# Moving the first half of each tile's output write from SyncE's DMA queue to GpSimd's, in a fused attention and feed-forward kernel

## The chip, the cores and the metric

One Trainium2 chip; the program runs on its 8 cores, each on its own 1024 tokens, with no exchange between them. The metric is the device time in microseconds of the slowest core. Engines are called by the profile's short names: PE is TensorE, PEld its weight load, DVE VectorE, ACT ScalarE, POOL GpSimd, SP SyncE. SPq and POOLq are the instruction queues of SP and POOL where they issue DMAs.

## The reference, cut to what matters

x is 2 x 4096 tokens of 4096 features, float32. Each token attends within itself: its q, k and v are matrices of 128 positions (d) by heads, and the softmax runs over the 128 x 128 scores of that one token.

```
xn   = layernorm(x)
q    = xn @ Wq (128 x 32 heads);  k, v = xn @ Wk, Wv (128 x 8 heads, repeated 4 times)
s    = q k^T / sqrt(128)          # for each token: 128 x 128, summed over the heads
attn = softmax(s);  o = attn v    # for each token: 128 x 32
ffn  = xn @ W^T + bias + LoRA term chosen by the batch index
out  = x + o + ffn
```

## The kernel before, in words

Each core does five stages. Stage 1 normalises 8 tiles of 128 tokens and transposes them into `xnT`. Stage 2 multiplies 48 slices of weights by all 1024 tokens (q, k, v), and stage 3 transposes q and k and writes them to a DRAM scratch, `qkscr`. Stage 4 multiplies 32 more slices for the feed-forward part and leaves the result in `ffno`. All weight slices (`wsl`) are loaded by POOL's queue.

Stage 5, the attention, is the one that is changed. It runs over 8 tiles (`tt`, 0 to 7) of 128 tokens, each in 4 chunks of 32 tokens (`cki`, 0 to 31). The order on every engine is written out by hand, and engines meet at semaphores.

- SP issues, for each chunk, the loads of `qst` and `kst` from `qkscr` (L722, L724; two buffers each), after PE has done the scores of the chunk two before. After the loads of chunk 3 of tile `tt` (from tile 2 on) it issues `emit_out(tt - 2)`: the write of the first 64 tokens of tile `tt - 2` (L710 waits for DVE, L711 is the DMA). The last two come after its loop. These writes count on semaphores `OD`.
- POOL issues, for each tile, two loads of x into `xasm` (L752, one for 64 tokens each), laid out as d by (token, head). `xasm` has three buffers; the first, `xasm_e`, lies apart, is free before stage 5, and so is loaded early. From tile 3 on the loads first wait (L749, L750) for both halves of the output of tile `tt - 3` to have landed, since they reuse its buffer. Then POOL issues `emit_out1(tt - 2)` (L735, L736): the write of the last 64 tokens of tile `tt - 2`, counted on `OG`.
- PE does the scores (L777) and, for each token, the attention output and its denominator (L794, L797). ACT does the exponentials (L816).
- DVE scales the results of every 16 tokens (L828, L833), and at the end of a tile adds `tmpa_full` and `ffno` to `xasm` in place (L845, L851), the first half of the tile, then the second. It waits for both x loads of that tile first. `vmark_half0[tt]` is DVE's count when the first half is done, `vmark_tile[tt]` when both are.

Every load or write of half a tile is 1 MB in pieces of 128 bytes on the DRAM side (32 heads of float32).

Of the kernel before, what the change touches and what calls it, by code (L numbers as in the profile page):

```python
# [16 lines left out]
P = 128  # L17
TPC = 1024
NT = TPC // P
# [14 lines left out]
def build(taps=DEBUG_TAPS, phases=5):  # L34
# [13 lines left out]
    out_d = nc.dram_tensor("out", [TPC, 4096], F32, kind="ExternalOutput").ap()  # L48
# [12 lines left out]
    with ExitStack() as ctx:  # L61
# [37 lines left out]
        OD = [S(ctx, nc, f"OD{i}") for i in range(3)]  # L99
        OG = [S(ctx, nc, f"OG{i}") for i in range(3)]  # L100
# [4 lines left out]
        VEC = S(ctx, nc, "VEC")  # L105
# [12 lines left out]
        @block.gpsimd  # L118
        def _(g):
            g.dma_start(out=id_sb[:], in_=id_d).then_inc(GQ.h, 16)  # L120
            g.dma_start(out=bq_sb[:], in_=bq_d).then_inc(GQ.h, 16)
            g.dma_start(out=bk_sb[:], in_=bk_d).then_inc(GQ.h, 16)
            g.dma_start(out=bv_sb[:], in_=bv_d).then_inc(GQ.h, 16)
            g.dma_start(out=fb_sb[:], in_=fb_d).then_inc(GQ.h, 16)
            g.dma_start(out=lsi_sb[:], in_=lsi_d).then_inc(GQ.h, 16)
            g.dma_start(out=bsel_sb[:], in_=bsel_d).then_inc(GQ.h, 16)
            GQ.n += 7 * 16
            for ft in range(2):
                g.dma_start(out=wsl[ft][:].rearrange("p (c f) -> p c f", f=P),
                            in_=wall[ft].rearrange("(c p) f -> p c f", p=P))\  # L130
                    .then_inc(WQ[ft].h, 16)
                WQ[ft].n += 16
# [529 lines left out]
        vmark_half0 = {}  # L662
# [16 lines left out]
            return 32 * (tt // 3 + 1)  # L679

        def od_mark(tt):
            return 16 * (tt // 3 + 1)

        with ExitStack() as p5ctx:
            def p5sb(n_, s_):
# [4 lines left out]
            xasm = [xasm_e] + [  # L690
                p5ctx.enter_context(nc.sbuf_tensor(f"xasm{i}", [P, P * 32], F32, side="right"))
                for i in range(1, 3)]
# [8 lines left out]
            @block.sync  # L701
            def _(sy):
                sy.wait_ge(BO[0].h, 8 * 16)
                sy.wait_ge(BO[1].h, 8 * 16)
                sy.wait_ge(SCA.h, p4_sca_end)
                if taps:
                    sy.wait_ge(SQ.h, tap_xnT_sq)

                def emit_out(tt):
                    sy.wait_ge(VEC.h, vmark_half0[tt])  # L710
                    sy.dma_start(  # L711
                        out=out_d[tt * P: tt * P + 64, :]
                        .rearrange("t (d h) -> d t h", h=32),
                        in_=xasm[tt % 3][:, 0:2048]
                        .rearrange("d (t h) -> d t h", h=32)).then_inc(OD[tt % 3].h, 16)
                    OD[tt % 3].n += 16

                for cki in range(4 * NT):
                    if cki >= 2:
                        sy.wait_ge(TEN.h, ten_schunk(cki - 2))  # L720
                    t0 = (cki // 4) * P + (cki % 4) * 32
                    sy.dma_start(out=qst[cki % 2][:].rearrange("j (t d) -> j t d", t=32),  # L722
                                 in_=scr5[0:8, t0:t0 + 32, :]).then_inc(QK[cki % 2].h, 16)
                    sy.dma_start(out=kst[cki % 2][:].rearrange("j (t d) -> j t d", t=32),  # L724
                                 in_=scr5[8:16, t0:t0 + 32, :]).then_inc(QK[cki % 2].h, 16)
                    QK[cki % 2].n += 32
                    if cki % 4 == 3 and cki // 4 >= 2:
                        emit_out(cki // 4 - 2)
                emit_out(NT - 2)
                emit_out(NT - 1)  # L730

            @block.gpsimd
            def _(g):
                def emit_out1(ttE):
                    g.wait_ge(VEC.h, vmark_tile[ttE])  # L735
                    g.dma_start(  # L736
                        out=out_d[ttE * P + 64:(ttE + 1) * P, :]
                        .rearrange("t (d h) -> d t h", h=32),
                        in_=xasm[ttE % 3][:, 2048:4096]
                        .rearrange("d (t h) -> d t h", h=32)).then_inc(OG[ttE % 3].h, 16)  # L740
                    OG[ttE % 3].n += 16

                if taps:
                    g.wait_ge(SQ.h, tap_xnT_sq)
                for tt in range(NT):
                    if tt == 1:
                        g.wait_ge(SCA.h, p4_sca_end)
                    if tt >= 3:
                        g.wait_ge(OD[tt % 3].h, od_mark(tt - 3))  # L749
                        g.wait_ge(OG[tt % 3].h, od_mark(tt - 3))  # L750
                    for hf in range(2):
                        g.dma_start(  # L752
                            out=xasm[tt % 3][:, hf * 2048:(hf + 1) * 2048]
                            .rearrange("d (t h) -> d t h", h=32),
                            in_=x_in[tt * P + hf * 64: tt * P + (hf + 1) * 64, :]
                            .rearrange("t (d h) -> d t h", h=32)).then_inc(XS[tt % 3].h, 16)
                        XS[tt % 3].n += 16
                    if tt >= 2:
                        emit_out1(tt - 2)
                emit_out1(NT - 2)  # L760
                emit_out1(NT - 1)
# [163 lines left out]
```

## Time and profile before

| | us |
|---|---|
| median of 3 runs | 1686.91 (1684.45 to 1687.95) |
| the profiled execution | 1678.96 |
| its span, slowest core (core 2) | 1677.4 |
| spans of the 8 cores | 1666.7 to 1677.4 |
| stage 5 begins on SP (first load of qst) | 1334.1 |
| last matmul of stage 5 ends, about | 1617 |

The span is from the first to the last instruction of a core. Times in the rows are counted from the span's start. A DMA instruction's own duration on POOL is the time that POOL spends on issuing it; the transfer lands later. In brackets behind it stands the idle time of the engine before it and what ended that. "issue" is idle time for which the profile shows no semaphore that came last.

### The profile page before, as it was taken

How to read it: one execution, taken by the hardware profiler on the slowest of the kernel's cores; microseconds unless marked ns; L12 is line 12 of the kernel's file. 1: busy time of each engine (PE TensorE's matmuls, PEld its weight loads, DVE VectorE, ACT ScalarE, POOL GpSimd, SP SyncE). 2: the span in 40 equal slices, each digit the busy share in tenths (PEclk: the TensorE clock that was granted, in tenths of full speed). 3: DMA queues.
4: the chain of work that ended last, by engine and by line, in shares of the span. 5: the costliest groups of instructions: out<-in, count | busy, mean ns of one | idle time of the engine just before them, and what ended most of it. 6: DMA issues, size and time to landing. Idle time of an engine off the chain costs nothing.

```text
span 1677.4 us, 20157 instructions; the slowest of 8 cores (1666.7 to 1677.4 us)
## 1 busy us (share of the span) xinstructions
PE 1380.7 (82%) x8600; PEld 689.9 (41%) x8705; DVE 260.9 (16%) x260; ACT 498.1 (30%) x496; POOL 264.9 (16%) x135
## 2 busy tenths in 40 slices
PE   1227899999999999999869999999999778676630
PEld 0113344444444444444334444444444356554420
DVE  6893200000000000000000000000000044544222
ACT  2553001100111033333333333333333356454420
POOL 6441111111111111111001111111101211111111
PEclk9999999999999999999969999999999855555555
DMA  9320977777777777777547777677777776988787
GB/s 227 139 86 9 86 76 76 76 77 77 78 77 78 77 79 77 79 77 79 66 88 75 76 75 71 69 71 69 74 75 76 89 98 82 117 116 109 102 123 100
DMA packets 440470, 144.76 MB, mean 86 GB/s; under 512 B 433136, under 2 KB 433168, under 8 KB 439312
## 3 DMA queue, kind: packets, MB, share of 16 engines
q0 software_dynamic: 340032, 109.92, 61.8%
q1 hardware_dynamic: 100352, 33.56, 10.8%
q8 instruction: 71, 1.16, 0.3%
q14 instruction: 15, 0.12, 0.0%
HBM read 207.20 MB, written 20.97 MB: 136 GB/s over the span
## 4 chain that ended last, share of the span: by engine, by line
PE 70%; issue 12%; DMA 8%; DVE 4%; ACT 2%; POOL 2%; POOLq 0%; SPq 0%; ACTq 0%; DVEq 0%
PE qk_ps L426 39%; PE f_ps L610 26%; DMA out<-xasm 3%; PE s_ps L777 2%; DMA out<-xasm_e 1%; DVE lnst L227 1%; DMA qkscr<-tsb 1%; DVE lnst L216 1%; DMA wsl<-wall 1%; PE f_ps L615 1%; POOL xasm L752 1%; ACT ebf L816 1%; DVE lnst L212 1%; DMA kst<-qkscr 1%; PE xa_ps L441 1%
## 5 line engine op out<-in xcount | busy, mean ns | idle before, releaser
L426 PE MATMUL qk_ps<-xnT,wsl 128*128 128x512 bf16 x3010 | 663.2, 380 | 8.8 <-DMA wsl<-wall 4.0
L426 PEld LDWEIGHTS qk_ps<-xnT,wsl 128*128 128x128 bf16 x3072 | 301.1, 98 | 370.2 <-issue 10.5
L610 PE MATMUL f_ps<-xnT,wsl 128*128 128x512 bf16 x2005 | 446.2, 380 | 4.8 <-ACT tsb L550 2.4
L610 PEld LDWEIGHTS f_ps<-xnT,wsl 128*128 128x128 bf16 x2048 | 198.1, 98 | 250.6 <-issue 17.3
L642 ACT ACTIVATE ffno<-f_ps,fb_sb 128x512 f16<-128x512 f32 x64 | 152.5, 2629 | 299.0 <-PE f_ps L615 299.0
L828 DVE RECIPROCAL rdb<-b_ps 128x16 f32<-128x16 f32 x64 | 16.1, 252 | 1260.5 <-PE b_ps L797 1260.5
L777 PE MATMUL s_ps<-qst,kst 8*128 8x128 bf16 x1024 | 135.7, 298 | 84.8 <-DMA kst<-qkscr 45.4
L816 ACT ACTIVATE ebf<-s_ps 128x512 bf16<-128x512 f32 x256 | 139.8, 595 | 134.0 <-PE s_ps L777 133.5
L379 POOL DMA_DIRECT2D wsl<-wall x46 | 77.2, 1679 | 588.8 <-PE qk_ps L426 563.5
L465 ACT ACTIVATE qsks<-qk_ps,bqss 128x512 bf16<-128x512 f32 x16 | 36.8, 2536 | 372.2 <-PE qk_ps L426 372.2
L777 PEld LDWEIGHTS s_ps<-qst,kst 8*128 8x128 bf16 x1024 | 90.6, 125 | 122.9 <-issue 109.6
L593 POOL DMA_DIRECT2D wsl<-wall x32 | 53.6, 1676 | 458.9 <-PE f_ps L615 434.6
L283 PE MATMUL tr_ps<-id_sb,xn 128*128 128x128 bf16 x256 | 33.8, 302 | 109.5 <-ACT xn L258 100.3
L283 PEld LDWEIGHTS tr_ps<-id_sb,xn 128*128 128x128 bf16 x256 | 22.9, 130 | 120.1 <-issue 116.8
L794 PE MATMUL a_ps<-vall,ebf 128*128 128x32 bf16 x1024 | 59.8, 188 | 9.4 <-DVE tmpa_full L833 9.4
L199 POOL TENSOR_TENSOR sqscr<-xt 128x2048 f32<-128x2048 f32 x16 | 57.2, 3599 | 54.7 <-DVE lnst L212 51.1
L794 PEld LDWEIGHTS a_ps<-vall,ebf 128*128 128x128 bf16 x1024 | 56.3, 104 | 16.3 <-issue 16.3
L481 ACT ACTIVATE vall<-qk_ps,bv_sb 128x512 bf16<-128x512 f32 x16 | 38.2, 2634 | 72.4 <-PE qk_ps L426 72.4
L797 PE MATMUL b_ps<-vall,ebf 128*128 128x1 bf16 x1024 | 58.4, 165 | 0.5 <-issue 0.5
L481 ACT ACTIVATE qsks<-qk_ps,bk_sb 128x512 bf16<-128x512 f32 x16 | 36.7, 2531 | 73.8 <-PE qk_ps L426 73.8
L797 PEld LDWEIGHTS b_ps<-vall,ebf 128*128 128x128 bf16 x1024 | 56.7, 104 | 0.0
L752 POOL DMA_DIRECT2D xasm<-x_in x10 | 27.5, 2753 | 124.1 <-issue 44.9
(70 smaller groups left out, 463.9 us busy)
## 6 DMA issues: line engine op xcount, KB each, us to landing
wsl<-wall POOLq DMA_DIRECT2D x80, 1024.0 KB, 10.0
xt<-x_in SPq DMA_DIRECT2D x8, 2048.0 KB, 10.3
xasm<-x_in POOLq DMA_DIRECT2D x10, 1024.0 KB, 13.7
xasm_e<-x_in POOLq DMA_DIRECT2D x6, 1024.0 KB, 13.8
out<-xasm SPq DMA_DIRECT2D x5, 1024.0 KB, 16.6
out<-xasm POOLq DMA_DIRECT2D x5, 1024.0 KB, 15.9
qkscr<-tsb SPq DMA_DIRECT2D x16, 256.0 KB, 2.7
out<-xasm_e POOLq DMA_DIRECT2D x3, 1024.0 KB, 14.6
```

Of the source, the lines that this page charges most:

```text
L199: g.tensor_tensor(sq2[h][:], xt[tt % 3][:, h * 2048:(h + 1) * 2048], xt[tt % 3][:, h * 2048:(h + 1) * 2048], ALU.mult).then_inc(PL.h, 1)
L283: tr = t.transpose(tr_ps[b4 % 2][:, c * P:(c + 1) * P], xnt_[tt % 2][:, cc * P:(cc + 1) * P], id_sb[:])
L379: g.dma_start(out=wsl[ft % 2][:].rearrange("p (c f) -> p c f", f=P), in_=wall[ft].rearrange("(c p) f -> p c f", p=P))\
L426: mm = t.matmul(qk_ps[bank + half][:], wsl[ft % 2][:, c * P:(c + 1) * P], xnT[:, c * TPC + half * 512: c * TPC + (half + 1) * 512], start= ...
L481: s.activation(dst, qk_ps[bank + half][:], AF.Identity, bias=bias).then_inc(SCA.h, 1)
L593: g.dma_start(out=wsl[ft % 2][:].rearrange("p (c f) -> p c f", f=P), in_=wall[ft].rearrange("(c p) f -> p c f", p=P))\
L610: t.matmul(f_ps[bank + half][:], wsl[ft % 2][:, c * P:(c + 1) * P], xnT[:, c * TPC + half * 512: c * TPC + (half + 1) * 512], start=(c == ...
L642: s.activation(fv[:, half * 512:(half + 1) * 512, hh], f_ps[bank + half][:], AF.Identity, bias=fb_sb[:, hh:hh + 1]).then_inc(SCA.h, 1)
L777: mm = t.matmul(s_ps[gidx % 2][:, k4 * P:(k4 + 1) * P], kst[cki % 2][:, ts * P:(ts + 1) * P], qst[cki % 2][:, ts * P:(ts + 1) * P], start= ...
L794: t.matmul(a_ps[vs % 2][:, (ts % 16) * 32:(ts % 16) * 32 + 32], ebf[cki % 2][:, ts * P:(ts + 1) * P], vrep, start=True, stop=True)
L797: mmb = t.matmul(b_ps[vs % 2][:, ts % 16:ts % 16 + 1], ebf[cki % 2][:, ts * P:(ts + 1) * P], vall[:, tok * 9 + 8:tok * 9 + 9], start=True, ...
L816: s.activation(ebf[cki % 2][:, g * 512:(g + 1) * 512], s_ps[gidx % 2][:], AF.Exp).then_inc(SCA.h, 1)
```

## The change

The write of a tile's first half is taken out of SP's stream and put into POOL's, just ahead of the write of the second half. Both now count on `OG`, so `od_mark` counts 32 for a tile, and POOL's load of tile `tt` waits for `OG` alone. SP's stream in stage 5 holds only the loads of `qst` and `kst`. The bytes moved and their layout are the same.

```
         def od_mark(tt):
-            return 16 * (tt // 3 + 1)
+            return 32 * (tt // 3 + 1)
...
-                def emit_out(tt):
-                    sy.wait_ge(VEC.h, vmark_half0[tt])
-                    sy.dma_start(
-                        out=out_d[tt * P: tt * P + 64, :]
-                        .rearrange("t (d h) -> d t h", h=32),
-                        in_=xasm[tt % 3][:, 0:2048]
-                        .rearrange("d (t h) -> d t h", h=32)).then_inc(OD[tt % 3].h, 16)
-                    OD[tt % 3].n += 16
...
-                    if cki % 4 == 3 and cki // 4 >= 2:
-                        emit_out(cki // 4 - 2)
-                emit_out(NT - 2)
-                emit_out(NT - 1)
...
                 def emit_out1(ttE):
+                    g.wait_ge(VEC.h, vmark_half0[ttE])
+                    g.dma_start(
+                        out=out_d[ttE * P: ttE * P + 64, :]
+                        .rearrange("t (d h) -> d t h", h=32),
+                        in_=xasm[ttE % 3][:, 0:2048]
+                        .rearrange("d (t h) -> d t h", h=32)).then_inc(OG[ttE % 3].h, 16)
                     g.wait_ge(VEC.h, vmark_tile[ttE])
...
-                    OG[ttE % 3].n += 16
+                    OG[ttE % 3].n += 32
...
                     if tt >= 3:
-                        g.wait_ge(OD[tt % 3].h, od_mark(tt - 3))
                         g.wait_ge(OG[tt % 3].h, od_mark(tt - 3))
```

## Rows read from the trace of the kernel before

**Rows 1.** The page: its heading, and the chain that ended last, by engine.

```profile
span 1677.4 us, 20157 instructions; the slowest of 8 cores (1666.7 to 1677.4 us)
...
PE 70%; issue 12%; DMA 8%; DVE 4%; ACT 2%; POOL 2%; POOLq 0%; SPq 0%; ACTq 0%; DVEq 0%
```

**Rows 2.** Chain of waits that ended last, stage 5 (start, duration, what).

```profile
1411.83 1.08 PE s_ps L777 x8
...
1413.74 9.74 DMA out<-xasm_e
...
1424.21 2.76 POOL xasm_e L752
1426.96 11.51 issue
```

**Rows 3.** POOL's timeline in stage 5: start, us, engine, line, operation.

```profile
1300.85 1.67 POOL L593 DMA_DIRECT2D wsl<-wall  x1 [12.63 <-PE f_ps L615]
1302.52 2.76 POOL L752 DMA_DIRECT2D xasm_e<-x_in  x1
1318.08 2.76 POOL L752 DMA_DIRECT2D xasm_e<-x_in  x1 [12.80 <-issue]
1334.66 2.75 POOL L752 DMA_DIRECT2D xasm<-x_in  x1 [13.82 <-ACT ffno L642]
1349.13 2.76 POOL L752 DMA_DIRECT2D xasm<-x_in  x1 [11.72 <-issue]
...
1375.24 2.76 POOL L752 DMA_DIRECT2D xasm<-x_in  x1 [10.06 <-issue]
1389.40 2.76 POOL L736 DMA_DIRECT2D out<-xasm_e  x1 [11.40 <-issue]
1424.21 2.76 POOL L752 DMA_DIRECT2D xasm_e<-x_in  x1 [32.05 <-DMA out<-xasm_e]
...
1497.14 2.76 POOL L736 DMA_DIRECT2D out<-xasm  x1 [11.64 <-issue]
1512.25 2.76 POOL L752 DMA_DIRECT2D xasm<-x_in  x1 [12.35 <-DMA out<-xasm]
...
1541.22 2.77 POOL L736 DMA_DIRECT2D out<-xasm_e  x1 [12.45 <-issue]
1556.81 2.75 POOL L752 DMA_DIRECT2D xasm_e<-x_in  x1 [12.82 <-DMA out<-xasm_e]
...
1608.55 2.76 POOL L752 DMA_DIRECT2D xasm<-x_in  x1 [16.63 <-DMA out<-xasm]
1623.89 2.75 POOL L752 DMA_DIRECT2D xasm<-x_in  x1 [12.58 <-issue]
1635.64 2.77 POOL L736 DMA_DIRECT2D out<-xasm  x1 [9.00 <-issue]
1651.86 2.76 POOL L736 DMA_DIRECT2D out<-xasm_e  x1 [13.45 <-issue]
1664.59 2.76 POOL L736 DMA_DIRECT2D out<-xasm  x1 [9.97 <-issue]
```

**Rows 4.** DVE's timeline: last addition of tile 0, first and last of tile 7.

```profile
1380.45 2.29 DVE L851 TENSOR_TENSOR xasm_e<-xasm_e,ffno 128x2048 f32<-128x2048 f32 x1
...
1635.50 2.29 DVE L845 TENSOR_TENSOR xasm<-xasm,tmpa_full 128x2048 f32<-128x2048 f32 x1 [18.37 <-DMA xasm<-x_in]
...
1642.68 2.29 DVE L851 TENSOR_TENSOR xasm<-xasm,ffno 128x2048 f32<-128x2048 f32 x1
```

**Rows 5.** Who waited for whom from 1300 us on: total, times, longest.

```profile
PE s_ps L777 <- DMA kst<-qkscr: 45.4, 9, 9.9
```

**Rows 6.** Windows: engines' busy time, then PE clock, share of the DMA engines, GB/s.

```profile
1349.00:1362.00 13.00, 10.89 (x184) 8.34 (x183) 2.69 (x7) 7.87 (x15) 2.76 (x1) 0.50 0.67 97
1414.00:1424.00 10.00, 8.37 (x138) 6.62 (x135) 3.56 (x8) 5.49 (x11) 0.00 (x0) 0.50 1.04 132
```

**Rows 7.** SP's timeline: its last DMA.

```profile
1640.26 0.37 SPq L711 DMA_DIRECT2D out<-xasm  x1
```

## The prediction, made before the changed kernel was run

> **What bounds the kernel now.** I read the page first. Its heading gives a span of 1677.4 us, and 70% of its chain that ended last is PE [rows 1], the matmuls of stages 2 and 4. The change touches none of these, so I went on to the chain in order of time, from the place where stage 5 writes its first output. PE's scores stand there for the last time at 1411.83. From 1413.74 on the chain is SP's first output write, 9.74 us to landing, and then POOL's queue alone: a load of x, 11.5 us of "issue", and so on to the end [rows 2]. So for the last 264 us of the span the path runs along POOL's queue.
>
> POOL's own timeline shows how that queue moves [rows 3]. The loads of tiles 1 and 2 and the first output behind them have no semaphore to wait for: the first output's condition, DVE's last addition of tile 0, was met at about 1382.7 [rows 4]. Yet the five start 54.74 us apart (1334.66 to 1389.40), 13.69 us each, of which POOL is busy for 2.75. Outputs behind one another do the same: 1635.64, 1651.86 and 1664.59, though DVE had been done since 1645.0 [rows 3, 4]. The next 1 MB transfer of this form begins about when the one before it lands. The queue holds one of them at a time, reads and writes alike. The DMA engines are not full during this: one load alone in its window keeps them at a share of 0.67 and 97 GB/s, while SP's output without a POOL transfer beside it reaches 1.04 and 132 GB/s [rows 6]. POOL's queue is therefore a line of places of about 13 to 15 us, and SP's transfers run beside it.
>
> Where POOL must wait for an output to land before a load, the output's place is a little longer: 1497.14 to 1512.25 is 15.11 us, 1541.22 to 1556.81 is 15.59, mean 15.35. At the end, with no traffic of PE's chunks, places are shorter: 11.75 us for a load (1623.89 to 1635.64), 12.73 for an output (1651.86 to 1664.59), and 12.8 from the last output's start to the end of the span [rows 1, 3].
>
> The four tile periods from tile 3's first load to tile 7's take 1608.55 - 1424.21 = 184.3 us, 46.1 each, for three places in POOL's line [rows 3]. DVE waits 18.37 us for the loads of tile 7 [rows 4], so the compute engines are ahead of POOL's line.
>
> **What the change does, part by part.**
>
> *SP's stream.* Eight output writes leave it. The loads of `qst` and `kst` no longer stand behind 1 MB of output in one queue. PE's waits for them, 45.4 us in nine pieces [rows 5], can shrink. Worth on the end: nothing, since the path is POOL's line, which PE and DVE already wait for. Were that line out of the way, this would be a gain of up to those 45 us.
>
> *The first wait.* SP issues tile 0's first half only at 1413.74, behind the loads of the twelfth chunk, and POOL's load of tile 3 has stood idle for 32.05 us behind it, to 1424.21 [rows 2, 3]. After the change POOL issues that half at 1389.40, as its condition is long met, and the second half one place later. With traffic beside both, I take 15.35 for each, and the first load of tile 3 starts at 1389.40 + 2 x 15.35 = 1420.1. The hole is filled by the new transfer: a gain of 4.1 us only.
>
> *The periods of tiles 3 to 6.* Now four places stand in a line: load, load, output, output, and the next load waits for the last to land. Before, the fourth ran beside them. For a load's place I take 13.3 us, between 13.69 with full chunk traffic and 11.75 with none, nearer to the first since the chunks go on, only thinner. For output to output, 14.0, between 15.35 and 12.73. For output to load, 14.7, nearer to 15.35 which it is. The period is 13.3 + 13.3 + 14.0 + 14.7 = 55.3 us against 46.1. Tile 7's first load starts at 1420.1 + 4 x 55.3 = 1641.3 (before 1608.55). Part of the relief from SP's outputs is in these values: periods now hold places stretched by them, as 1608.55 to 1623.89, 15.34 us [rows 3].
>
> *The end.* Two loads, 2 x 13.3, bring the first half of tile 5's output to 1667.9. Tile 7's loads have landed by then, and DVE's additions take 1645.0 - 1635.5 = 9.5 us [rows 4], done at 1677.4, long before tile 7's turn; they stay hidden unless the outputs of tiles 5 and 6 took under 10 us together. Six outputs stand in a line where three stood, and SP's last write, at 1640.26, no longer runs beside them [rows 7]. Five places of 12.73 and 12.8 to the end: 1667.9 + 63.7 + 12.8 = 1744.4.
>
> That is 26 places from 1389.40 (2 + 16 + 2 + 5 + 1), where POOL had 18 transfers from there. The sum: -4.1 for the first wait, +36.8 for four periods (4 x 9.2), and +34.3 behind tile 7's first load (103.1 against 68.85): +67.0 us on the span of 1677.4. On the profiled execution's own time, 1678.96, it gives 1746; the median of the runs is 1686.91, 8 us above that execution, and with the same difference it is 1754. POOL's eight new issues of 2.76 us each lie within the places.
>
> Eight places more at 12.73 to 15.35 would be 102 to 123 us. The forecast is smaller because holes (the 32.05 us and the waits for landings that are slower beside SP's writes) are used up.
>
> *The bounds.* Low: 10 loads at 11.75 and 16 outputs at 12.73 are 321 us, an end at 1711, +33. High: 10 loads at 14.47, the longest of the undisturbed (1334.66 to 1349.13), and 16 outputs at 15.59 are 394 us, an end at 1783, +106. Neither end is likely for all 26; PE's chunks run on through most of the stretch but thinner.
>
> A rule of the Trainium skill speaks against this forecast (DMA: Bandwidth & Descriptors, section "Issuing engines are not separate DMA queues"): DMAs of all issuing engines share the same 16 DMA engines, and spreading them saves only the issue time. By it the move would cost no more than POOL's issues, the rival just below. The rows above disagree as far as transfers of this form on POOL's queue go: their engines were a third idle.
>
> **The rivals.**
>
> *1: one queue is as good as two.* The new half costs POOL its 2.76 us of issue, and the next transfer starts at once, so that everything else keeps its times. For it: a weight load was followed by a load of x after 1.67 us (1300.85, 1302.52), so POOL's queue can hold two transfers of some form. Against it: the very next load waited to 1318.08, and so did every pair of 1 MB pieces of this form behind it, outputs too [rows 3]. The time: tile 3's load starts at 1389.40 + 2.76 + 15.35 = 1407.5, 16.7 earlier; seven more issues put back 19.3; +2.6 us, a median of 1690.
>
> *2: as 1, and the places also lose the stretch from SP's writes: faster.* The period is 13.3 + 13.3 + 2.76 + 15.35 = 44.7; 1407.5 + 4 x 44.7 + 26.6 = 1612.9; three pairs of 2.76 + 12.73 come to 46.5; the end at 1659.4, -18 us, a median of 1669. It decides where an added half-output costs POOL less than 2.76 + 18/8 = 5.0 us in place of 13 to 15. For it speaks that bytes moved are the same and the engines have room; against it, the same rows as against 1.
>
> *3: outputs in a row are slow.* 1635.64 to 1651.86 is 16.22 us, and I have put that down to SP's write at 1640.26 beside it. If it is instead what two writes to DRAM behind each other cost, 16 outputs at 16.22 and 10 loads at 14.47 make 404 us, +116, a median of 1803. Against it: the next pair takes 12.73.
>
> **How the numbers follow.** The forecast has 0.85, rival 1 has 0.04, rival 2 has 0.06, rival 3 has 0.05. Differences of 0.2% (3.4 us) are about what a measurement of this kernel can tell. Slower is 0.85 + 0.05 = 0.90, same 0.04, faster 0.06. The predicted median is 1754. The range runs from 1726 to 1786 (+39 to +99): it takes in nearly all between the bounds of +33 and +106, leaves out the two rivals below and the third, and with them no more than 2 in 10.
>
> **What would show it.** Right: POOL's timeline with outputs in pairs, 13 to 15 us from start to start; about 55 us from one tile's first load to the next one's; tile 3's first load at about 1420 and tile 7's at 1641; DVE's last addition of tile 7 at about 1677 and six outputs in a row at the end, the last starting at about 1731; SP with no output; PE's last matmul later, with waits for DVE in place of those for `kst`. Wrong: pairs of outputs 3 us apart (rivals 1 and 2), or places that shrink to 12 us and less once SP's writes are gone, which would put the end under 1711.

## The result, and the profile after

The changed kernel takes 1745.81 us (median of 9 runs) against 1685.97 for the kernel before (10 runs): 1.0355 times as long, 95% interval 1.0333 to 1.0377, or +59.8 us. In some executions the cores of a die run slower whatever the kernel; the ratio and its interval leave these out, the medians don't. The profiled execution took 1745.8 us, the one of before 1678.96.

The page of the changed kernel, its heading and the chain by engine, which answer to [rows 1]:

```profile
span 1744.1 us, 20257 instructions; the slowest of 8 cores (1729.2 to 1744.1 us)
...
PE 65%; issue 18%; DMA 7%; POOL 4%; DVE 4%; ACT 1%; POOLq 0%; DVEq 0%; ACTq 0%; SPq 0%
```

"issue" has grown from 12% of the span to 18%, which is from about 200 to about 310 us. PE's busy time in the page is nearly the same (1380.7 us, now 1389.2, with 105 more of its matmuls recorded). The slowest core is now core 3; before it was core 2, whose span went from 1677.4 to 1739.5.

POOL's timeline in stage 5 of the changed kernel, on core 3, to be laid beside [rows 3]. L725 is the moved write, L731 the second half's, L746 the loads:

```profile
1377.58 2.76 POOL L746 DMA_DIRECT2D xasm<-x_in  x1 [10.76 <-issue]
1392.15 2.76 POOL L725 DMA_DIRECT2D out<-xasm_e  x1 [11.80 <-issue]
1407.10 2.77 POOL L731 DMA_DIRECT2D out<-xasm_e  x1 [12.19 <-issue]
1422.27 2.76 POOL L746 DMA_DIRECT2D xasm_e<-x_in  x1 [12.41 <-DMA out<-xasm_e]
...
1630.76 2.77 POOL L731 DMA_DIRECT2D out<-xasm  x1 [9.91 <-issue]
1644.51 2.75 POOL L746 DMA_DIRECT2D xasm<-x_in  x1 [10.98 <-DMA out<-xasm]
1656.28 2.76 POOL L746 DMA_DIRECT2D xasm<-x_in  x1 [9.02 <-issue]
1668.06 2.76 POOL L725 DMA_DIRECT2D out<-xasm  x1 [9.02 <-issue]
1680.75 2.77 POOL L731 DMA_DIRECT2D out<-xasm  x1 [9.94 <-issue]
...
1731.42 2.76 POOL L731 DMA_DIRECT2D out<-xasm  x1 [9.92 <-issue]
```

The writes stand in pairs, 12.7 to 15 us from start to start, and none 3 us behind another. Six of them run in a row at the end. From tile 3's first load to tile 7's it is 222.2 us, 55.6 for each tile against 46.1.

The waits of the compute engines, from 1300 us on, to be laid beside [rows 5], and DVE's last addition of tile 7, beside [rows 4]:

```profile
PE a_ps L788 <- DVE tmpa_full L827: 68.3, 3, 26.7
DVE xasm L839 <- DMA xasm<-x_in: 65.5, 3, 24.8
...
PE s_ps L771 <- DMA kst<-qkscr: 15.2, 2, 9.9
```

```profile
1675.10 2.29 DVE L845 TENSOR_TENSOR xasm<-xasm,ffno 128x2048 f32<-128x2048 f32 x1
```

The first two of these in the kernel before were:

```profile
PE a_ps L794 <- DVE tmpa_full L833: 9.4, 1, 9.4
DVE xasm L845 <- DMA xasm<-x_in: 24.5, 2, 18.4
```

PE's waits for kst did fall, from 45.4 us to 15.2. That bought nothing: DVE now waits for late x, and PE behind it for DVE.

What happens inside a place (the time from one transfer's start on POOL to the next one's) shows in the DMA engines' share and rate over 1680 to 1744 us, five writes and nothing else, in 40 slices of 1.6 us:

```profile
DMA  0049999300599982006999820079998200899971
GB/s 0 0 61 138 120 125 128 82 0 0 74 136 120 125 123 77 0 0 90 125 125 125 123 67 0 0 102 123 125 125 120 59 0 0 113 123 125 125 123 46
```

The DMA engines are full at about 125 GB/s for some 8 us (1 MB in pieces of 128 bytes), and then empty for about 3 us, the time of POOL's next issue, with slow edges. At that rate 1 MB takes 8.4 us, so a third of every place of 12.7 us is not transfer.

### The profile page after: what moved, and what is told of

Its sections match the earlier page's. It is cut to its first block, busy times and chain, and to the rows that moved or that the text cites. A ratio compares the mean times of both kernels' runs of the same rounds, so it can differ in the third digit from the quotient of the medians.

```text
span 1744.1 us, 20257 instructions; the slowest of 8 cores (1729.2 to 1744.1 us)
## 1 busy us (share of the span) xinstructions
PE 1389.2 (80%) x8705; PEld 690.5 (40%) x8705; DVE 260.5 (15%) x260; ACT 498.2 (29%) x496; POOL 287.0 (16%) x143
## 4 chain that ended last, share of the span: by engine, by line
PE 65%; issue 18%; DMA 7%; POOL 4%; DVE 4%; ACT 1%; POOLq 0%; DVEq 0%; ACTq 0%; SPq 0%
PE qk_ps L426 37%; PE f_ps L610 26%; DMA out<-xasm 2%; DMA out<-xasm_e 2%; POOL xasm L746 2%; DVE lnst L227 1%; POOL out L725 1%; DMA qkscr<-tsb 1%; DVE lnst L216 1%; DMA wsl<-wall 1%; PE f_ps L615 1%; DVE lnst L212 1%; PE xa_ps L441 1%; POOL xasm_e L746 1%; DVE lnst L220 1%
## 5 line engine op out<-in xcount | busy, mean ns | idle before, releaser
L426 PEld LDWEIGHTS qk_ps<-xnT,wsl 128*128 128x128 bf16 x3072 | 301.3, 98 | 370.1 <-issue 10.3
L746 POOL DMA_DIRECT2D xasm<-x_in x10 | 27.6, 2756 | 114.9 <-issue 66.9
## 6 DMA issues: line engine op xcount, KB each, us to landing
xasm_e<-x_in POOLq DMA_DIRECT2D x6, 1024.0 KB, 12.9
```

The source lines that it names most:

```text
L426: mm = t.matmul(qk_ps[bank + half][:], wsl[ft % 2][:, c * P:(c + 1) * P], xnT[:, c * TPC + half * 512: c * TPC + (half + 1) * 512], start= ...
L746: g.dma_start(out=xasm[tt % 3][:, hf * 2048:(hf + 1) * 2048] .rearrange("d (t h) -> d t h", h=32), in_=x_in[tt * P + hf * 64: tt * P + (hf ...
```

## Experiments

Each is told against the kernel before, run on the same chip beside it. The theory: POOL's queue is a line of places, because a second transfer of this size isn't let in beside the first. The main rivals: the transfers themselves are the bound, so the queue doesn't matter; or POOL's wait for SP's late first write was hidden behind other work anyway, so that ending it is worth nothing.

**1. All writes on SP.** The kernel before, with both halves in `emit_out`, at the same points of SP's stream, and none on POOL.

```
+                    sy.wait_ge(VEC.h, vmark_tile[tt])
+                    sy.dma_start(out=out_d[tt * P + 64:(tt + 1) * P, :] ..., in_=xasm[tt % 3][:, 2048:4096] ...)
...
-                    if tt >= 2:
-                        emit_out1(tt - 2)
-                emit_out1(NT - 2)
-                emit_out1(NT - 1)
```

> Theory (POOL's queue is a line in which only one 1 MB transfer of 128-byte pieces is under way, about 12 to 15 us a place): from 1389 us on POOL has only the ten loads of x, so its line can't set the end any more; PE's 28.5 us a tile, the writes and PE's waits for kst behind them do. I expect a median of 1640 to 1680 us, about 1665, and POOL idle for tens of us before the loads of tiles 3 to 7. Rival (a write is as dear on one queue as on another, since all run on the same DMA engines): the same time as the kernel before, within 4 us.

1669.95 us, ratio 0.9911 (0.9876 to 0.9946). With the same bytes in the same layout the kernel takes 76 us less than the changed one. POOL's timeline has the hole that was expected before tile 3's loads, and SP's timeline shows the pace of its own queue at the end, where writes are issued as fast as it takes them:

```profile
1438.38 2.75 POOL L748 DMA_DIRECT2D xasm_e<-x_in  x1 [57.08 <-DMA out<-xasm_e]
```

```profile
1639.58 7.03 SPq L717 DMA_DIRECT2D out<-xasm_e  x1
1646.69 7.12 SPq L711 DMA_DIRECT2D out<-xasm  x1
1653.90 7.14 SPq L717 DMA_DIRECT2D out<-xasm  x1
```

A write takes 7.2 us from start to start there, against 12.7 on POOL's queue.

**2. The first halves not written at all.** This leaves out 8 MB of a core's 16 MB of output (the expectation says 4 MB, which is too little).

```
-                    if cki % 4 == 3 and cki // 4 >= 2:
-                        emit_out(cki // 4 - 2)
-                emit_out(NT - 2)
-                emit_out(NT - 1)
...
-                        g.wait_ge(OD[tt % 3].h, od_mark(tt - 3))
```

> The writes of the first halves are left out (4 MB of the output is not written), all else as in the kernel before. This prices what those writes cost beside POOL's line. Theory: no wait for SP's late write, three places a tile of 13.3, 13.3 and 14.7 us, and three outputs behind the last loads: end of the span at about 1635, -43 us against the kernel before. The changed kernel then is these places plus eight more of 12.7 to 15 us. Rival (SP's writes took DMA time from POOL's places and the late write was hidden anyway): the places stay at 13 to 15 and so does the end, within 10 us of the kernel before.

1644.10 us, ratio 0.9758 (0.9713 to 0.9803), about -41 us. POOL's timeline, the places of tile 3 and of the end:

```profile
1393.03 2.76 POOL L723 DMA_DIRECT2D out<-xasm_e  x1 [10.72 <-issue]
1408.42 2.76 POOL L738 DMA_DIRECT2D xasm_e<-x_in  x1 [12.63 <-DMA out<-xasm_e]
...
1579.09 2.76 POOL L738 DMA_DIRECT2D xasm<-x_in  x1 [10.26 <-DMA out<-xasm]
...
1628.31 2.76 POOL L723 DMA_DIRECT2D out<-xasm  x1 [9.90 <-issue]
```

The period is (1579.09 - 1408.42) / 4 = 42.7 us for three places. The changed kernel's 55.6 is this and 12.9 more, one place. So SP's writes cost the kernel before about 41 us in all, by the late first one and by stretched places, and on POOL's queue they cost 41 + 60 = 101 us: eight places of 12.6. With SP's write gone the place of 16.22 us in [rows 3] (1635.64 to 1651.86) is 12.66 us (1602.98 to 1615.64).

**3. The first half written one tile earlier, still by SP.**

```
-                    if cki % 4 == 3 and cki // 4 >= 2:
-                        emit_out(cki // 4 - 2)
-                emit_out(NT - 2)
+                    if cki % 4 == 2 and cki // 4 >= 1:
+                        emit_out(cki // 4 - 1)
                 emit_out(NT - 1)
```

> The kernel before with one thing moved: SP issues a tile's first half-write about one tile earlier (behind the loads of chunk 2 of the next tile). It gives the benefit of the change, no hole of 32 us before tile 3's loads, without its cost. Theory: tile 3's first load at about 1407 in place of 1424, three places a tile as before, a median of about 1662. Rival (the hole was hidden behind compute, or the early writes take from POOL's places what they free): within 5 us of the kernel before.

1665.81 us, ratio 0.9897 (0.9877 to 0.9917), -17 to -18 us. In POOL's timeline the hole of 32.05 us [rows 3] is now 12.38:

```profile
1406.65 2.76 POOL L751 DMA_DIRECT2D xasm_e<-x_in  x1 [12.38 <-DMA out<-xasm_e]
...
1590.05 2.76 POOL L751 DMA_DIRECT2D xasm<-x_in  x1 [11.81 <-DMA out<-xasm]
```

The period stays at (1590.05 - 1406.65) / 4 = 45.9 us, as before. So the hole was not hidden: on core 2 the time from POOL's first write to tile 3's first load falls from 34.8 to 15.9 us, once, and the median falls by nearly as much. The change reached for the same gain with places that cost more.

**4. Loads in long rows.** The changed kernel with x loaded with its tokens on the partitions, in rows of 8 KB, so that its output's values are not the reference's.

```
-                            out=xasm[tt % 3][:, hf * 2048:(hf + 1) * 2048].rearrange("d (t h) -> d t h", h=32),
-                            in_=x_in[tt * P + hf * 64: tt * P + (hf + 1) * 64, :].rearrange("t (d h) -> d t h", h=32))
+                            out=xasm[tt % 3][:, hf * 2048:(hf + 1) * 2048],
+                            in_=x_in[tt * P:(tt + 1) * P, hf * 2048:(hf + 1) * 2048])
```

> The changed kernel with x loaded in rows of 8 KB, tokens on the partitions, so that the output's values are not the reference's; bytes and number of DMAs are the same. If a place is set by the number of 128-byte pieces, the loads almost leave the line (places of 3 to 5 us), 16 outputs stay in it, and the median falls to about 1630 us, 115 under the changed kernel. If a place is set by bytes or is a fixed time for each DMA on this queue, the loads still take 12 to 14 us each and the time stays at about 1746.

1627.37 us, ratio 0.9657 (0.9624 to 0.9691), 118 us under the changed kernel. POOL's timeline:

```profile
1414.59 1.11 POOL L746 DMA_DIRECT2D xasm_e<-x_in  x2 [11.79 <-DMA out<-xasm_e]
1415.75 2.78 POOL L725 DMA_DIRECT2D out<-xasm  x1
1431.46 2.78 POOL L731 DMA_DIRECT2D out<-xasm  x1 [12.94 <-issue]
```

Both loads (1 MB each, 0.55 us to issue) and the write behind them are issued within 4 us; the next write waits. The number of pieces sets a place, not the bytes and not the DMA as such.

Pieces are counted here from the layout in the kernel, one for each run of 128 bytes. The profile counts packets, which are something else on POOL's queue: five writes are 1360 packets there (1680 to 1744 us of the changed kernel), 272 each, while three on SP's queue are 24537 (1639 to 1661 us of experiment 1). Packets are not what fills the queue: the two loads and the write that stand in it together here are 560 packets (1414 to 1431 us), more than the 544 of two writes, which never do.

**5. Writes of 60 of 64 tokens.** The changed kernel, both writes shortened, so that 8 of every 128 tokens are not written.

```
-                        out=out_d[ttE * P: ttE * P + 64, :]
+                        out=out_d[ttE * P: ttE * P + 60, :]
...
-                        out=out_d[ttE * P + 64:(ttE + 1) * P, :]
+                        out=out_d[ttE * P + 64: ttE * P + 124, :]
```

> The changed kernel whose 16 writes carry 60 of their 64 tokens (7680 pieces of 128 bytes in place of 8192; 8 of every 128 tokens are not written). Theory of room: two of 8192 pieces don't stand in POOL's queue together, but 4096 and 8192 do, and three of 4096 do and a fourth doesn't; so the room is between 12288 and 16384 pieces, and if it lies near the top, 7680 + 7680 fit. Then the second write of a pair is issued about 3 us behind the first, six writes at the end run with no gap at about 8 us each in place of 12.7, and the median falls to about 1676, 70 us under the changed kernel. Rival (the queue waits for the landing of each large transfer): only the transfer itself gets 6% shorter, 0.5 us a write, and the median is about 1738.

1645.49 us, ratio 0.9773 (0.9746 to 0.9800), 100 us under the changed kernel, for 6% fewer bytes written. More than I expected: not only pairs of writes stand in the queue together, a load of 8192 pieces and a write of 7680 do too. POOL's timeline:

```profile
1461.55 2.76 POOL L746 DMA_DIRECT2D xasm<-x_in  x1 [11.10 <-issue]
1464.31 2.62 POOL L725 DMA_DIRECT2D out<-xasm  x1
1473.47 2.63 POOL L731 DMA_DIRECT2D out<-xasm  x1 [6.54 <-issue]
1486.85 2.76 POOL L746 DMA_DIRECT2D xasm<-x_in  x1 [10.74 <-DMA out<-xasm]
...
1606.15 2.62 POOL L725 DMA_DIRECT2D out<-xasm_e  x1 [9.79 <-issue]
1608.76 2.62 POOL L731 DMA_DIRECT2D out<-xasm_e  x1
1626.35 2.63 POOL L725 DMA_DIRECT2D out<-xasm  x1 [14.97 <-issue]
```

15872 pieces stand together, 16384 never did. The rival's 0.5 us a write falls. One part of the theory came out too good: I expected about 8 us a write for the six at the end. They take 10.3 (1584.75 to the end of the span at 1646.6), since the DMA engines stood empty ahead of each of the last two pairs.

**6. 1 MB cut into two, the whole output written.** The changed kernel with `for qr in range(4)` and 32 tokens in each load and write on POOL, marks raised to match.

> The changed kernel with each 1 MB transfer of stage 5 on POOL cut into two of 512 KB (4096 pieces of 128 bytes each). If what keeps the next transfer back is room for pieces (a weight load of 4096 pieces and a load of 8192 stood in the queue together, two of 8192 never did), two or three of these are under way at once, the time from the last piece to landing is hidden, and 1 MB takes about 10.5 us in place of 12.7 to 14: a median near 1670, 75 us under the changed kernel. Rival (the queue takes one transfer at a time whatever its size): every cut adds its own start and landing, and the median is 1746 or up to 40 us above.

1674.70 us, ratio 0.9933 (0.9909 to 0.9957), 71 us under the changed kernel. POOL's timeline:

```profile
1593.13 5.05 POOL L741 DMA_DIRECT2D xasm<-x_in  x3 [6.10 <-DMA out<-xasm]
1607.67 1.68 POOL L741 DMA_DIRECT2D xasm<-x_in  x1 [9.49 <-issue]
```

Three of 4096 pieces go in at once (12288), the fourth, which would make 16384, waits. That is the same bound as in experiment 5, from transfers of another size.

**7. 62, 62 and 4 tokens.** As experiment 6, with the cuts `((0, 62), (62, 124), (124, 128))`.

> The changed kernel, complete, with each tile's loads and writes on POOL cut into 62, 62 and 4 tokens (7936, 7936 and 512 pieces) in place of 64 and 64. Theory: two of these fit in the queue's room (7680 + 8192 did), so that only the waits for landed writes before a load leave the DMA engines empty. About 8.4 us for each MB at 125 GB/s and one gap of 4 to 5 us a tile: a median of 1655 to 1680, 65 to 90 us under the changed kernel, from the same bytes on the same queue and one DMA more for each load and write pair. Rival (the gain with 60 tokens came from the 6% that was not written): within 10 us of 1746.

1700.00 us, ratio 1.0062 (1.0031 to 1.0093): 46 us under the changed kernel, but 20 above the upper end of what I expected. POOL's timeline at the end:

```profile
1653.52 5.38 POOL L726 DMA_DIRECT2D out<-xasm_e  x2
1674.32 0.76 POOL L726 DMA_DIRECT2D out<-xasm_e  x1 [15.42 <-issue]
1675.07 5.38 POOL L726 DMA_DIRECT2D out<-xasm  x2
```

The two large ones go in together, as the theory says. I had overlooked that the third, of 512 pieces, brings the sum to 16384 again, so it is held back, and the next pair behind it. It went in at 1674.32, after both large ones had landed (14.4 and 17.8 us behind their starts, at 1667.9 and 1674.0), not after the first, so the queue ran empty once a pair: 21.6 us for 1 MB twice, against 25.4. The rival, that the 6% of bytes made experiment 5, gives 1736 to 1756 and falls.

**8. All writes on SP, a tile earlier.** Experiment 1 with the two calls one tile earlier, behind chunks 2 and 3:

```
-                    if cki % 4 == 3 and cki // 4 >= 2:
-                        emit_out(cki // 4 - 2)
+                    if cki % 4 >= 2 and cki // 4 >= 1:
+                        emit_out(cki // 4 - 1, cki % 4 - 2)
```

> All writes on SP, the first half of tile t behind the loads of chunk 2 and the second behind those of chunk 3 of tile t + 1. POOL has only loads, and the waits for landed writes are gone from its path. What is left is the DMA engines' own pace, about 8.4 us for each MB on POOL's queue and 7.1 us on SP's in pieces of 128 bytes: 34 us a tile with kst and qst, and PE's waits for kst behind a write. I expect about 1640, 30 us under the run with all writes on SP two tiles late. If lateness of the writes did not matter there, it stays at 1670.

1647.72 us, ratio 0.9778 (0.9754 to 0.9803), 22 us under experiment 1 where I expected 30. Tile 3's first load starts at 1407.71 in place of 1438.38.

**9. Quarters.** Experiment 1 with writes of 32 tokens, one behind each chunk's loads (`if cki >= 6: emit_q((cki - 6) // 4, (cki - 6) % 4)`), and loads of 32 tokens on POOL.

> All writes on SP in quarters of a tile, one behind the loads of each chunk, and the loads of x on POOL in quarters, so that several stand in its queue. From about 1380 us the DMA engines have 10 MB to load (84 us), 16 MB to write (114 us) and qst and kst (about 25 us): 223 us, to 1603, against PE's 28.5 us a tile to about 1567 and a tail of 35 us. I expect a median of 1610 to 1635, the fastest of all.

1632.57 us, ratio 0.9705 (0.9680 to 0.9729). It is complete and beats both kernels, by 3.0% and by 6.5%.

**10. Its qst and kst loads on ACT,** behind each chunk's exponentials.

```
+                        if cki + 2 < 4 * NT:
+                            load_qk(cki + 2)      # qst and kst, issued by ACT
```

> The run with quarters, and the loads of qst and kst issued by ACT behind each chunk's exponentials, so that they no longer stand behind SP's writes; PE waited 28 us for kst there. If those waits set PE's pace, the median falls by 10 to 25 us to about 1612. If the DMA engines themselves are the bound (they were busy 92% of stage 5), or ACT's issues lengthen the chain of scores and exponentials, it stays within 5 us of 1632 or rises.

1626.67 us, ratio 0.9646 (0.9612 to 0.9681), some 6 us under experiment 9, less than the 10 to 25 that I expected. The two intervals just touch, so that even this gain is small against the noise. PE's waits for kst stayed almost as they were, experiment 10 first, then 9:

```profile
PE s_ps L755 <- DMA kst<-qkscr: 25.8, 5, 7.9
```

```profile
PE s_ps L763 <- DMA kst<-qkscr: 28.4, 9, 6.2
```

So standing behind SP's writes in one queue was not their main cause; sharing the DMA engines with them may be, but no run separates that. It has the lowest time of all: 3.5% under the kernel before.

## Why the prediction was right

**The path was POOL's line.** Right. Taking transfers out of it (experiments 1 and 2) or making its loads short (experiment 4) shortened the end, and putting transfers in lengthened it, while PE's gain on kst (30 us less waiting) did nothing.

**One transfer at a time.** Right for these transfers, and the reason is now known more closely: not a rule of one, but room for at least 15872 and under 16384 pieces (experiments 5 to 7). I had taken two halves of 8192 as "one place each" from their spacing alone; the weight load in front of the first load [rows 3] already showed that it was no rule of one transfer. The window of [rows 6] that I read as one load alone also holds loads of qst and kst. The changed kernel has the case without them: from 1680.75 to 1693.44, one write and nothing else, the share is 0.59 and the rate 83 GB/s, so the reading that the engines were a third idle stands.

**The terms.** On core 3, from the first write's start to tile 3's first load: 30.1 us against 30.7 forecast. The period: 55.6 against 55.3; its four kinds of place came to 14.3, 13.3, 13.3 and 14.7 where I had put 13.3, 13.3, 14.0 and 14.7, so errors of +1.0 and -0.7 us nearly cancelled. Behind tile 7's first load: 99.6 against 103.1, as the two last loads took 11.77 us each, with no chunk traffic beside them, where I had kept 13.3. The last five places were 12.65 to 12.69, forecast 12.73. The span came to 1744.1 against 1744.4 forecast, and that this is so close is luck. The sum was made from core 2's rows, and the slowest core is now core 3, whose line started 2.75 us later than core 2's had, which made up for most of the last term. Core 2's span grew to 1739.5, by 62.1 us in place of 67.0: 3.3 us of the difference is the line itself (351.7 us from its first write's start to the end, 355.0 forecast, nearly all of it the two last loads), the rest an earlier start (1387.82). The line itself varies little between cores, 347.8 to 351.9 us.

**The events named.** DVE's last addition ended at 1677.4 (about 1677 forecast), the last write started at 1731.42 (about 1731), and SP wrote nothing.

**The median.** The forecast of 1754 is 8 us above the 1745.8 measured. Two terms were off. The last loads' places were put too high, as above. And the last step carried the 8 us between the profiled execution and the median of before over to after, where the profiled execution lay on the median. The lengthening is 59.8 us between medians and 66.8 between profiled executions, so that the second agrees with the +67.0 of the forecast is luck too.

**The rivals.** The two by which POOL could take the new write at once would need it in the queue beside the write or load ahead. In experiment 5 this happened, with writes 6% smaller, and the time fell by 100 us: the mechanism exists, and at most 512 pieces too many kept it away. A slow pair of writes (rival 3) is not seen: all five distances at the end are 12.7, and in experiment 2, where SP writes nothing, the place that took 16.22 us takes 12.66. So the 16.22 us came from SP's write beside it.

Of the rule of the Trainium skill that spoke against the forecast (DMA: Bandwidth & Descriptors, "Issuing engines are not separate DMA queues"), the part that the choice of engine changes only the issue time did not hold here. The move lengthened the kernel by 59.8 us, and POOL's eight new issues of 2.76 us are only 22. The same page, in "SWDGE vs HWDGE vs iDMA", says that GpSimd appends the descriptors of its DMAs to rings kept in SBUF, while SP's never touch these. By that, room that counts pieces is what one would look for, and experiments 4 to 7 agree.

**What stays open.** When room comes free. In experiment 5 the write at 1473.47 went in as soon as the load two before it had landed (1473.1), while the write between them was still under way. But the write at 1626.35 waited for both writes of the pair ahead (landed at 1620.2 and 1626.0), though by count (7680 + 7680) it had room after the first. In experiment 7 the small one waited for both large ones too. Room counted in pieces says who must wait, not until when.

## What to carry to other kernels

Before moving a DMA to another queue, look at the start-to-start distances of the transfers already on it: where they are far above the issue time and no semaphore explains them ("issue"), the queue itself is the bound, and every transfer added costs one whole distance. On GpSimd's queue count the pieces of transfers that should overlap: here up to 15872 stood together and 16384 did not, so halves of 8192 pieces run one by one, with about 4 of 12.7 us empty. A wait that a late write causes is better shortened by issuing the write earlier where it is (-18 us here) than by giving it to the queue that waits for it (+60 us).

## What the runs showed of the hardware that I had not expected

POOL's queue has room for 15872 pieces of 128 bytes but not for 16384, whatever the size of the transfers that they come in (experiments 5 to 7). A load with 8 KB rows costs POOL 0.55 us to issue, one of 8192 pieces 2.76, 7680 pieces 2.62, 4096 pieces 1.69 and 512 pieces 0.76. Nothing moves during the issue of a transfer that stands alone in the queue (two empty slices of 1.6 us at each place). In pieces of 128 bytes the DMA engines are full at about 125 GB/s on POOL's queue; SP's queue takes a write of the same pieces every 7.2 us, which is about 146 GB/s.
